# Reordering the head of an expert stage: the router copied first, the first step's weights in two halves

## What was changed

On ScalarE the copy of the turned router moves ahead of the weight casts. ScalarE and VectorE take the first four groups of weights in two halves: the two groups of gate, then the rows of batch 0, then the two groups of up, then the rows of batch 1. TensorE waits for the router's copy only ahead of the transposes into bank 3, and step 0 waits for the gate weights ahead of the gate products and for the up weights ahead of the up products (in later steps the wait ahead of the gate is likewise for two groups less than before).

```diff
--- before.py
+++ after.py
@@ -2081,11 +2081,12 @@
                     last = nc.tensor.transpose(ps[:, 3, c * E:(c + 1) * E], core.router[:, c * P:(c + 1) * P],
                                                ident[0:E, 0:E])
                 last.then_inc(router_turned, 1)
-                pe.wait_ge(router_kept, 1)
                 for b in range(B):
                     pe.wait_ge(xm_ready, (b + 1) * TB // 2)
                     pe.wait_ge(sem("head_on_act"), NT + (b + 1) * TB // 2)
                     for c in range(C):
+                        if b and c:
+                            pe.wait_ge(router_kept, 1)
                         for t in range(TB):
                             last = nc.tensor.transpose(ps[:, 2 * b + c, t * P:(t + 1) * P],
                                                        xm[:, b * TB + t, c * P:(c + 1) * P], ident[:])
@@ -2110,11 +2111,11 @@
 
                     b, a = n // HID, n % HID
                     bank = 4 + 2 * (n % 2)
-                    pe.wait_ge(kept_dve, quad_kept[a // 4])
                     pe.wait_ge(xm_lo_kept, C * (b + 1))
                     if n >= 2:
                         pe.wait_ge(prod_ready, n - 1)
                     for which, w in enumerate((gate_r, up_r)):
+                        pe.wait_ge(kept_dve, quad_kept[a // 4] - C * (1 - which))
                         for i, (c, wp, xp) in enumerate((c, *parts) for c in range(C) for parts in PRODUCTS):
                             last = nc.tensor.matmul(ps[:, bank + which, :], w[:, wp, c, a, :],
                                                     xm_r[:, xp, c, b * T:(b + 1) * T], start=i == 0,
@@ -2159,14 +2160,14 @@
                     nc.scalar.copy(four(groups[n][1][HI]), four_tiles(groups[n][0])).then_inc(kept_act, 1)
 
                 after.head_on_act(act, core.ln_eps[:], x, xm, range(1, NT, 2))
-                for n in range(FIRST):
-                    high_weights(n)
                 act.wait_ge(router_turned, 1)
                 nc.scalar.copy(router_t[:].rearrange("p c e -> p (c e)"), ps[:, 3, 0:C * E]).then_inc(router_kept, 1)
-                for n in range(B * C):
-                    act.wait_ge(xm_turned, n + 1)
-                    own = (n % C, slice((n // C) * T, (n // C + 1) * T))
-                    nc.scalar.copy(xm_r[:, HI, own[0], own[1]], ps[:, n, :]).then_inc(xm_hi_kept, 1)
+                for b in range(B):
+                    for n in range(C * b, C * (b + 1)):
+                        high_weights(n)
+                    for n in range(C * b, C * (b + 1)):
+                        act.wait_ge(xm_turned, n + 1)
+                        nc.scalar.copy(xm_r[:, HI, n % C, b * T:(b + 1) * T], ps[:, n, :]).then_inc(xm_hi_kept, 1)
                 for n in range(B * C):
                     own = (n % C, slice((n // C) * T, (n // C + 1) * T))
                     act.wait_ge(xm_lo_kept, n + 1)
@@ -2263,13 +2264,13 @@
                                     ALU.subtract) \
                         .then_inc(kept_dve, 1)
 
-                for n in range(FIRST):
-                    low_weights(n)
-                for n in range(B * C):
-                    own = (n % C, slice((n // C) * T, (n // C + 1) * T))
-                    dve.wait_ge(xm_hi_kept, n + 1)
-                    V.tensor_tensor(xm_r[:, LO, own[0], own[1]], ps[:, n, :], xm_r[:, HI, own[0], own[1]],
-                                    ALU.subtract).then_inc(xm_lo_kept, 1)
+                for b in range(B):
+                    for n in range(C * b, C * (b + 1)):
+                        low_weights(n)
+                    for n in range(C * b, C * (b + 1)):
+                        dve.wait_ge(xm_hi_kept, n + 1)
+                        V.tensor_tensor(xm_r[:, LO, n % C, b * T:(b + 1) * T], ps[:, n, :],
+                                        xm_r[:, HI, n % C, b * T:(b + 1) * T], ALU.subtract).then_inc(xm_lo_kept, 1)
 
                 def choose():
                     dve.wait_ge(scores_kept, 1)
```

## The program it belongs to

```python
g = x @ sw1.T
u = x @ sw2.T                                    # shared: 1024 hidden columns
shared_out = silu(g) * u @ sw3.T
scores = sigmoid(x @ router_w.T)                 # 8 experts
_, top_idx = top_k(scores + expert_bias, 2)
top = take_along_axis(scores, top_idx)
top = top / (top.sum(-1, keepdims=True) + 1e-09)
combine = zeros((T, 8)).at[arange(T)[:, None], top_idx].add(top)
h1, h2 = split(einsum('td,ehd->teh', x, w12), 2)  # routed: 8 x 128 hidden columns
h = silu(h1) * h2
out = shared_out + einsum('ted,te->td', einsum('teh,edh->ted', h, w3), combine)
```

## Where the time went without the edit

| what | value |
|---|---|
| median of 3 runs | 476.74 us (476.24 to 477.44) |
| the profiled execution, its time | 476.85 us |
| its span in the profile | 475.1 us |
| TensorE products (PE) busy | 367.0 us, 77% |
| VectorE (DVE) busy | 294.2 us, 62% |
| ScalarE (ACT) busy | 254.9 us, 54% |
| GpSimd (POOL) busy | 122.4 us, 26% |
| granted TensorE clock, mean | 0.886 |

### Its profile

One profiled execution on the slowest core, in us unless ns is written; L12 is line 12 of the kernel. 1 busy time (PEld: TensorE's weight loads), 2 busy tenths in 40 slices (PEclk: granted clock), 3 DMA queues, 4 the chain that ended last, 5 costly groups with the idle time before them and its releaser, 6 DMA issues. The chain is left out here.

```text
span 475.1 us, 10071 instructions
## 1 busy us (share of the span) xinstructions
PE 367.0 (77%) x4130; PEld 291.6 (61%) x4130; DVE 294.2 (62%) x622; ACT 254.9 (54%) x471; POOL 122.4 (26%) x148
## 2 busy tenths in 40 slices
PE   2999778866699766522158898846999999999993
PEld 1544567765477655311156455636888888888883
DVE  5799997796436565999973567784584211422223
ACT  2889774475457775582332457648745333354323
POOL 5393001400000015000017200030233665323661
PEclk9999989897999999555558959996899999999998
DMA  7790000000000000000000000000014500000001
GB/s 220 246 351 20 0 0 1 2 0 0 0 3 3 1 3 1 1 0 1 0 0 4 4 3 5 3 1 1 0 36 146 178 0 1 0 2 15 31 1 44
DMA packets 12489, 15.82 MB, mean 33 GB/s; under 512 B 2046, under 2 KB 10644, under 8 KB 12444
## 3 DMA queue, kind: packets, MB, share of 16 engines
q1 hardware_dynamic: 12444, 15.18, 10.2%
HBM read 14.09 MB, written 1.08 MB: 32 GB/s over the span
## 5 line engine op out<-in xcount | busy, mean ns | idle before, releaser
L2328 DVE TENSOR_TENSOR third<-third,ps 128x512 f32<-128x512 f32 x32 | 22.0, 686 | 81.7 <-PE ps L2119 67.7
L2249 POOL TENSOR_TENSOR hidden_r<-third,hidden_r 128x512 fp32r<-128x512 f32 x31 | 41.2, 1329 | 89.3 <-ACT hidden_r L2190 89.3
L2135 PEld LDWEIGHTS ps<-down_r,hidden_r 128*128 128x128 f32 x384 | 49.2, 188 | 3.2 <-POOL hidden_r L2249 0.9
L2135 PE MATMUL ps<-down_r,hidden_r 128*128 128x256 f32 x384 | 50.2, 280 | 0.7 <-POOL hidden_r L2249 0.7
L2119 PE MATMUL ps<-xm_r,gate_r 128*128 128x512 f32 x192 | 50.2, 398 | 0.0
L2190 ACT CAST hidden_r<-third 128x512 fp32r<-128x512 f32 x32 | 19.9, 623 | 56.4 <-PE ps L2135 56.4
L2119 PE MATMUL ps<-xm_r,up_r 128*128 128x512 f32 x192 | 50.0, 397 | 0.0
L2119 PEld LDWEIGHTS ps<-xm_r,up_r 128*128 128x128 f32 x192 | 36.9, 192 | 7.8
L1509 PE MATMUL ps<-ident,area 128*128 128x128 f32 x32 | 8.4, 414 | 40.4 <-DVE area L1839 40.4
L2119 PEld LDWEIGHTS ps<-xm_r,gate_r 128*128 128x128 f32 x192 | 34.8, 192 | 5.9 <-issue 0.2
L1509 PEld LDWEIGHTS ps<-ident,area 128*128 128x128 f32 x32 | 5.5, 207 | 43.2 <-DVE area L1839 43.2
(11 more groups left out here) (343 smaller groups left out, 838.1 us busy)
## 6 DMA issues: line engine op xcount, KB each, us to landing
stored<-share_dram SPq DMA_DIRECT2D x8, 512.0 KB, 5.9
stored<-in_L_ffn_sw_dram SPq DMA_DIRECT2D x3, 1024.0 KB
stored<-in_L_ffn_w_dram SPq DMA_DIRECT2D x1, 2048.0 KB
x<-L_attn_hidden_state_dram SPq DMA_DIRECT2D x4, 256.0 KB, 3.4
out_dram<-x SPq DMA_DIRECT2D x4, 256.0 KB, 2.2
w_nat<-in_L_attn_Wk_dram SPq DMA_DIRECT2D x1, 256.0 KB, 2.7
w_nat<-in_L_attn_Wv_dram SPq DMA_DIRECT2D x1, 256.0 KB, 2.9
w_nat<-in_L_attn_Wr_dram SPq DMA_DIRECT2D x1, 256.0 KB, 4.1
```

The lines of the kernel that those rows point to most:

```text
L2135: last = nc.tensor.matmul(ps[:, t // 2, t % 2 * D:(t % 2 + 1) * D], hidden_r[:, n % 2, hp, t * P:(t + 1) * P], down_r[:, wp, a, :], start= ...
L2249: nc.gpsimd.tensor_tensor(hidden_r[:, n % 2, LO, :], hidden[:, n % 4, :], hidden_r[:, n % 2, HI, :], ALU.subtract).then_inc(hidden_lo, 1)
L2328: V.tensor_tensor(hidden[:, n % 4, :], gated[:, n % 2, :], ps[:, 4 + 2 * (n % 2) + 1, :], ALU.mult) \
```

## Timing with the edit

The edit hardly moved the run time (-0.45%).

The kernel became faster, by a little under the amount of the forecast's likeliest case: 475.43 us median of 20 runs against 477.76 us of the kernel before in 20 runs beside it, ratio 0.9955 with a 95% interval of 0.9934 to 0.9976. On the 476.74 us known before, 0.9955 is 474.6 us, and the saving 2.1 us (1.1 to 3.1).

The account below looks back on a forecast made before the run. TensorE was taken to bound the last stage, so only its first step's start counts: gate products 2.25 us earlier, nothing behind changed, 476.74 - 2.25 = 474.5 us, 8 in 10 between 473.3 and 475.9.

Parts of the forecast that it names:

- the forecast's likeliest case: Whole kernel: the earlier start of the last stage arrives whole at the end, 476.74 - 2.25 = 474.5 us.
- the 2.25 us forecast: Last stage, first step: gate products start at about 325.5 instead of 327.75, 2.25 us earlier.
- the transposes waited for the router's copy: Head of the last stage: sixteen transposes waited 4.67 us for ScalarE's copy; freed, they all end near 324.8.
- VectorE's queue of remainders: Ahead of the gate products: two gate remainders (1.29 us) and two row remainders (0.69 each) from 322.7 end at 325.4.
- The clock: TensorE in the first step: an earlier rise gains up to 0.7 us; a gap before the products may cost as much.
- The rows for the scores: ScalarE ahead of the scores: rows copied by about 328.8, about when the up products end.
- The way to slower: First step and scores at TensorE's lower clock: second step 3.5 us later, about 480 us; slower given 0.07.

Follow-up runs that it names:

- the router's part alone: Kernel after the change, but the four weight groups again split in one block ahead of the rows and awaited together by step 0; ratio 1.0003 to the kernel before.
- the halves alone: Kernel after the change, but ScalarE copies the router behind the two gate groups and all transposes wait for that copy; ratio 0.9963 to the kernel before.

## Review

### Why the prediction was right, and where a size was off

**The main cause.** The last stage's first products start earlier, and TensorE, which was busy all the time between there and the tail by the profile (135.25 of 135.25 us before, 135.01 of 135.01 after), carries that to the end. Counted from the stage's square root, the gate products of step 0 started at 6.00 us instead of 8.50, the second step at 12.62 instead of 15.43, and the chain of waits ended 2.80 us sooner. The time fell to 0.9955 of the old (0.9934 to 0.9976), which is 2.1 us (1.1 to 3.1) of 476.74; the interval holds the 2.25 us forecast and the 2.80 us of the profiles alike.

**What held the start, and what released it.** The prediction said that the transposes waited for the router's copy, and that with this gone VectorE's queue of remainders (the low parts of the split weights and rows) sets the start. Both were shown. The transposes' idle time fell from 4.67 to 1.64 us, and the 0.35 us ahead of the gate products is ended by VectorE. At the gate each part alone gives about half: with the router's part and the weights in one block the gate started at 7.21 us, with TensorE idle 1.55 us until VectorE had the rows; with the halves but the router's copy still ahead of all transposes it started at 7.36, right behind the transposes. The gains of 1.29 and 1.14 us add up to 2.43, and together they gave 2.50. What each is worth in time stays open: the ratio was 1.0003 (0.9954 to 1.0051) with the router's part alone and 0.9963 (0.9927 to 0.9999) with the halves alone.

**The first size that was off.** The start was forecast 2.25 us earlier and came 2.50 us earlier. The forecast had VectorE take 1.29 us for two weight remainders and 0.69 for each row remainder, one after the other, 2.67 us in all. Back to back they overlap a little: the four ran from 325.35 to 326.56 + 1.28 = 327.84, 2.49 us.

**The clock, left open.** The prediction allowed up to 0.7 us either way, for an earlier rise or for a gap that would hold the clock down. It rose earlier: the gate products took 1.82 us instead of 2.24, at a granted clock of 0.88 where it had been 0.67 (1.00 is 2.4 GHz, 0.50 is 1.2 GHz), with a gap of only 0.35 us ahead of them. From the start of the gate to that of the up products that is 1.66 us instead of 2.07, 0.4 us gained. How much of it repeats is open: with the router's copy moved behind the gate weights, and the transposes and the gate as early, the gate products took 2.11 us. The Trainium skill, "TensorE: Matmul & The Clock Gate", section "What's actually happening", says that a hardware monitor sets the clock by how busy TensorE has been recently. The trace agrees: the clock was 0.50 when the transposes began, after 7.8 us (10.8 us before the change) with no products but the router's two, and it rose within the gate products in both kernels, 9.8 us after the square root before and 6.4 after, which is 4.8 and 4.4 us after the transposes had begun.

**A small step that missed.** The rows for the scores were to be copied by 9.55 us after the square root (328.8 on the clock of the trace before), about when the up products end. They were copied by 8.97, but the gate and up products were ahead of the forecast too, and TensorE's weight loads for the scores waited 0.27 us for ScalarE's last copy. It cost little: the gain is 2.50 at the gate, 2.91 at the up products (10.57 against 7.66), 2.92 at the scores (11.94 against 9.02) and 2.81 at the second step.

**The way to slower.** The case in which TensorE stays at its lower clock through the first step and the scores, near 480 us, did not occur. Its sum is a little short: a gate at 325.5, a step of 6.1 us and scores of 7.2 end at 338.8, which is 4.0 us and not 3.5 behind the 334.8 of before. The case came in part when step 0 waited for all four weight groups: TensorE idled 1.94 us ahead of the gate, the granted clock fell to 0.50 within the first step, and the chain ended 0.28 us later than before the change, although the gate started 1.21 us sooner. In the two profiles the split of that wait is thus worth 153.55 - 150.47 = 3.08 us at the end: 1.29 are the later gate, 1.37 the first step at the lower clock, and 0.44 came behind the start of step 1, where TensorE waited 0.45 us for VectorE. That is one profile; the timed ratio, 1.0021 (0.9979 to 1.0063), does not tell how often the clock falls so.

**What the change did not need.** Copying the router ahead of the gate weights brings nothing by itself. With the copy put behind the two gate groups and TensorE waiting for it only ahead of the bank that it shares, the gate started at 5.94 us and the chain ended at 150.61, against 6.00 and 150.47. No kernel was run with the copy left behind all four weight groups and only TensorE's wait moved.

### What to carry to other kernels

Put a wait directly ahead of the instruction that needs it: the router's copy was needed by four of sixteen transposes and held all of them back by 3.03 us (5.04 against 2.01 after the square root). When several engines prepare a first step, follow the order in which its pieces are used through every queue, because moving one wait alone only moved the idle time to the next queue (7.21 us against 6.00). When the span of two profiled executions hardly differs, count from an event at the start of the changed stretch: here that showed 2.80 us where the spans showed 0.2.

### What the runs showed that was not expected

An earlier start of TensorE is not always kept. The kernel with the router's part alone won 1.29 us at the gate and 0.37 at the end, as the granted clock was 0.51 over 7 us from within the scores on; the one with a single wait for the weights won 1.21 and lost 0.28. In both TensorE had idled (1.55 and 1.94 us) between the transposes and the first step, and filling that time with transposes that are thrown away brought the end forward by 1.20 and 1.56 us in the profiles. How much of this is the idle time is open: the clock rose anywhere from about 4.9 to 7.9 us after the square root in six kernels whose work on TensorE is the same up to 5.4, and no timed ratio resolves it. Ahead of the stage, where all the kernels are the same, it had fallen anywhere from 3.3 to 0.4 us before the square root. The same section of the Trainium skill's page "TensorE: Matmul & The Clock Gate" says that the monitor's window runs freely, so that the point of the rise varies from run to run, and puts this at half a microsecond either way. The rise does vary here, but over 3 us, and the measurement decides; by the same rule part of the loss may have been where the window lay.

In all eight profiles the clock fell once more around the end of the scores, whose 32 products have 8 columns each, from 2.0 us ahead of that end to 1.1 behind it: 0.61 on average over 4.4 us in the kernel after. What makes it fall there was not isolated. That stretch cost both kernels about the same, steps 1 to 3 taking 9.93 and 9.92 us.
